# Expert output bias moved from the token groups to the expert tiles, and layer-norm statistics split from normalisation in a new step order

**Trace summary.** One profiled execution on the slowest core, in us unless ns is written; L12 is line 12 of the kernel. 1 busy time (PEld: TensorE's weight loads), 2 busy tenths in 40 slices (PEclk: granted clock), 3 DMA queues, 4 the chain that ended last, 5 costly groups with the idle time before them and its releaser, 6 DMA issues.

```text
span 1668.4 us, 32824 instructions
## 1 busy us (share of the span) xinstructions
PE 1308.4 (78%) x9934; PEld 1093.2 (66%) x9935; DVE 1007.3 (60%) x2297; ACT 540.3 (32%) x1121; POOL 674.7 (40%) x677
## 2 busy tenths in 40 slices
PE   3787852547878878797797868752999999999994
PEld 3787751435555655655565455531999999999994
DVE  6677761556687787878778784546344444444442
ACT  3454530113233151423314232340333333333331
POOL 5476751353434354544434351334122322232231
PEclk9898985768987978888797887775999999999997
DMA  7221114212122022223201200702677777767775
GB/s 184 62 48 41 49 38 76 39 26 39 26 39 39 26 39 41 60 38 63 38 25 25 38 26 13 240 26 71 208 196 205 193 192 197 207 191 193 201 202 143
DMA packets 152200, 158.65 MB, mean 95 GB/s; under 512 B 81226, under 2 KB 131016, under 8 KB 152072
## 3 DMA queue, kind: packets, MB, share of 16 engines
q1 hardware_dynamic: 133176, 132.18, 29.6%
q0 software_dynamic: 13584, 17.78, 6.4%
q10 hardware_dynamic: 5376, 7.87, 1.7%
HBM read 130.06 MB, written 31.92 MB: 97 GB/s over the span
## 4 chain that ended last, share of the span: by engine, by line
PE 54%; DVE 16%; issue 7%; POOL 6%; ACT 2%; DMA 1%; SPq 1%; POOLq 0%; DVEq 0%; ACTq 0%
PE banks_b L1065 12%; PE banks_a L636 8%; PE banks_a L1052 8%; PE banks_b L1052 7%; PE banks_a L799 6%; PE banks_a L719 3%; PE banks_b L739 2%; PE banks_b L815 2%; POOL t_rstd L2051 1%; DVE dlow L1481 1%; POOL rows_in L2058 1%; DVE more L1519 1%; PE banks_b L751 1%; POOL sc L2045 1%; PE banks_a L1040 1%
## 5 line engine op out<-in xcount | busy, mean ns | idle before, releaser
L1065 PE MATMUL banks_b<-w2high,hid_h 128*128 x568 | 166.2, 293 | 0.0
L1940 DVE COPY xsT<-banks_a 128x256 f32<-128x256 f32 x71 | 30.2, 425 | 221.1 <-PE banks_a L1040 221.1
L1065 PE MATMUL banks_b<-w2high,hid_l 128*128 x568 | 160.4, 282 | 0.0
L1065 PE MATMUL banks_b<-w2low,hid_h 128*128 x568 | 160.3, 282 | 0.0
L799 PE MATMUL banks_a<-late,wff 128*128 128x512 f32 x256 | 125.3, 652 | 21.4 <-DVE early L1376 21.4
L1100 ACT ACTIVATE hid<-banks_a,b1c 128x128 f32<-128x128 f32 x288 | 82.4, 369 | 181.5 <-PE banks_a L1052 181.5
L1052 PE MATMUL banks_a<-xsT,w1slot 128*128 128x128 f32 x1152 | 136.3, 277 | 3.8 <-DMA w1slot<-L_cond_exp_w 3.8
L2038 POOL TENSOR_TENSOR sc<-sc,smx 128x1024 f32<-128x1024 f32 x32 | 63.3, 1998 | 182.4 <-DVE smx L1454 182.4
L1052 PEld LDWEIGHTS banks_a<-xsT,w1slot 128*128 128x128 f32 x1152 | 133.6, 194 | 4.2 <-issue 4.2
L2160 POOL DMA_INDIRECT sums<-ys,idxc x71 | 111.1, 1564 | 56.2 <-POOL idxc L2157 51.5
L1052 PE MATMUL banks_b<-xsT,w1slot 128*128 128x128 f32 x1120 | 130.8, 275 | 0.0
(11 more groups left out here) (371 smaller groups left out, 3234.4 us busy)
## 6 DMA issues: line engine op xcount, KB each, us to landing
w1slot<-L_cond_exp_w SPq DMA_DIRECT2D x71, 1024.0 KB, 5.6
early<-fside_Bx16xSxS SPq DMA_DIRECT2D x64, 256.0 KB, 6.0
xs<-rows_in SPq DMA_DIRECT2D x71, 129.0 KB, 4.8
w2raw<-L_cond_exp_w SPq DMA_DIRECT2D x8, 1024.0 KB, 13.2
r_ins<-x SPq DMA_DIRECT2D x72, 64.0 KB, 2.1
early<-x1n SPq DMA_DIRECT2D x8, 512.0 KB, 4.6
sums<-xres SPq DMA_DIRECT2D x8, 512.0 KB, 3.6
x1n<-xmT ACTq DMA_DIRECT2D x36, 64.0 KB, 2.0
```

Source lines behind the costliest of these rows:

```text
L1065: last = mm(bank8(6 + k)[:, 0:D], h[:, k, f, :], w[:, bass.ds(e * FC + f, 1), :].rearrange("p a n -> p (a n)"), start=(f + n == 0), stop=( ...
```

**Starting point.**

| | before |
|---|---|
| median of 3 runs | 1668.42 us (1665.39 to 1669.65) |
| profiled execution: time, span | 1670.17 us, 1668.4 us |
| PE busy | 1308.4 us, 78% |
| DVE busy | 1007.3 us, 60% |
| POOL busy | 674.7 us, 40% |
| ACT busy | 540.3 us, 32% |
| mean granted TensorE clock | 0.864 |

**Task.**

```python
# adapter: x = LN(x + adapter(x)) * ln_gamma + ln_beta, and the attention layer normalises it again
x = _ln(src) * (1.0 + scale) + shift
...
# mixture of experts, 8 experts, 2 per token
h = layernorm(x); h = token_norm(h) * gamma + beta
gates, idx = jax.lax.top_k(softmax(h_flat @ router_w), TOPK); gates = gates / gates.sum(-1, keepdims=True)
hid = relu(einsum('nd,edf->nef', h_flat, exp_w1) + exp_b1)
eout = einsum('nef,efd->ned', hid, exp_w2) + exp_b2
y = einsum('ned,ne->nd', eout, combine)
return x + y
```

**Patch.** The steps C.ct and C.b2 go, with the combine matrix that VectorE built for them in C.ge. Instead the second bias of all experts is loaded once to all partitions (b2rows), and each expert tile adds its expert's row to its output before the gate factor. The layer-norm steps A.r1, B.r2 and D.r3 keep the statistics only; the normalisations become the steps A.n1, B.n3 and D.n4, and the second layer norm of A becomes A.s2 and A.n2. ORDER is a new list, with C.rk, A.bias and the steps of A at other places.

```diff
-ORDER = ["B.s0", "D.h3", "C.h4", "A.x1", "C.tok", "B.e0", "B.m0", "D.f1a", "D.f1b", "B.bias", "A.dn", "C.hf",
-         "B.t0", "A.ex", "C.lg", "B.s1", "C.ge", "A.up", "D.f1c", "B.e1", "C.ct", "B.p0", "B.m1", "C.b2", "A.r1",
-         "D.f1d", "C.rk", "D.f2a", "D.f2b", "A.bias", "B.t1", "D.r3", "B.p1", "C.hr", "B.o", "A.x2", "B.r2",
-         "A.q", "A.k", "C.scat", "A.v0", "A.v1"]
+ORDER = ["A.x1", "B.s0", "D.h3", "A.dn", "B.bias", "C.h4", "B.e0", "A.ex", "C.tok", "D.f1a", "D.f1b", "B.m0",
+         "D.f1c", "C.hf", "D.f1d", "A.up", "B.t0", "A.r1", "A.n1", "B.p0", "C.lg", "B.s1", "A.s2", "C.ge",
+         "B.e1", "B.m1", "D.f2a", "A.n2", "D.f2b", "B.t1", "D.r3", "B.p1", "C.hr", "D.n4", "B.o", "A.x2", "B.r2",
+         "A.bias", "C.rk", "B.n3", "A.q", "C.scat", "A.k", "A.v0", "A.v1"]
...
             def store_x(i):
-                sp.wait_ge(*ub.read(i + 2, "b21"))
+                sp.wait_ge(sem("xres_ready"), i + 1)
...
+            sp.wait_ge(*ua.filled(NG + 1, "r31"))
+            sp.dma_start(b2rows[:, :, :], t["L3_cond_exp_b2"].partition_broadcast(P)).then_inc(sem("b2_loaded"), 16)
...
-            def c_ct(i):
-                pe.wait_ge(sem("cmix_ready"), i + 1)
-                ub.wait_free(pe, i + 2, "ct")
-                for n in range(TT):
-                    last = nc.tensor.transpose(ub.bank("ct")[0:NE, n * P:(n + 1) * P], cmix[:, n, :], ident[:, :])
-                ub.fill(last)
-
-            def c_b2(i):
-                pe.wait_ge(*ub.read(i + 2, "ct"))
-                for k in range(2):
-                    ub.wait_free(pe, i + 2, f"b2{k}")
-                    for h in range(2):
-                        n = 2 * k + h
-                        last = mm(ub.bank(f"b2{k}")[:, h * D:(h + 1) * D], ctT[:, n * P:(n + 1) * P], b2e[:, :],
-                                  start=True, stop=True)
-                    ub.fill(last)
...
             def a_r1(i):
-                normalise(i, ua, ["r10", "r11"], "A", "l1", nrow, EPS)
-
+                stats_of(i, ua, ["r10", "r11"], "A", "l1", EPS)
+
+            def a_n1(i):
+                normalise(i, ua, ["r10", "r11"], "A", "l1", nrow)
+
+            def a_s2(i):
                 v.wait_ge(sem("x2_ready"), i + 1)
                 stats(i, "A", [x2row[:, n, :] for n in range(TT)], "l2", EPS)
+
+            def a_n2(i):
                 v.wait_ge(sem("l2_rstd"), i + 1)
...
-                for k, a in enumerate((gp, gd)):
-                    last = tt(cm[:, k, :, :], oh[:, k, :, :], a[:, :].unsqueeze(2).broadcast_to([P, TT, NE]), ALU.mult)
-                after(last, "gate_step", 5 * i + 5)
-                tt(cmix[:, :, :], cm[:, 0, :, :], cm[:, 1, :, :], ALU.add).then_inc(sem("cmix_ready"), 1)
...
-            def c_b2(i):
-                v.wait_ge(sem("xres_ready"), i + 1)
-                for k in range(2):
-                    v.wait_ge(*ub.filled(i + 2, f"b2{k}"))
-                    x = xres[:, 2 * k:2 * k + 2, :]
-                    ub.done(tt(x, ub.bank(f"b2{k}").rearrange("p (a d) -> p a d", a=2), x, ALU.add), f"b2{k}")
...
+                e = v.value_load(meta[0:1, 0, part(t_, 1)], min_val=0, max_val=NE - 1)
+                after(tt(ys[:, k, :], bank8(6 + k)[:, 0:D], b2rows[:, bass.ds(e, 1), :].rearrange("p a n -> p (a n)"), ALU.add),
+                      "y_biased", t_ + 1)
                 v.wait_ge(sem("info_kept"), t_ + 1)
-                ts(ys[:, k, :], bank8(6 + k)[:, 0:D], info[:, part(t_, 1), 1:2].rearrange("p a b -> p (a b)"), None, ALU.mult)\
+                ts(ys[:, k, :], ys[:, k, :], info[:, part(t_, 1), 1:2].rearrange("p a b -> p (a b)"), None, ALU.mult)\
```

More of the change, by code:

```diff
@@ L74 @@
          "C.h4": [("h40", "act", 1), ("h41", "act", 2)], "C.lg": [("lg", "dve", 1)],
-         "C.hr": [("hr0", "act", 2), ("hr1", "act", 3)], "C.rk": [("rk", "dve", 1)], "C.ct": [("ct", "dve", 1)],
-         "C.b2": [("b20", "dve", 1), ("b21", "dve", 2)]}
+         "C.hr": [("hr0", "act", 2), ("hr1", "act", 3)], "C.rk": [("rk", "dve", 1)]}
 for duo in range(2):
@@ L80 @@
     FILLS[f"B.p{duo}"] = [(f"cx{duo}", "act", 0)]
+READ_AT = {"A.r1": "A.n1", "B.r2": "B.n3", "D.r3": "D.n4"}
 def in_order(streams):
-    return [(u[0], u[1], u[2:], LAG[s[0]] - LAG[streams[0]]) for s in ORDER if s[0] in streams for u in FILLS.get(s, ())]
+    return [(u[0], u[1], u[2:], LAG[s[0]] - LAG[streams[0]], ORDER.index(READ_AT.get(s, s)))
+            for s in ORDER if s[0] in streams for u in FILLS.get(s, ())]
 A_UNITS, B_UNITS = in_order("AD"), in_order("BC")
@@ L123, in read @@
         who = self.units[self.at[name]][1]
-        return self.read_by[who], self.count(i, [u[0] for u in self.units if u[1] == who], name)
+        return self.read_by[who], self.count(i, [u[0] for u in sorted(self.units, key=lambda u: u[4]) if u[1] == who], name)
     def wait_free(self, pe, i, name):
@@ L137, in wait_free @@
                 before = max(here)
-                who = self.units[before[1]][1]
-                last[who] = max(last.get(who, before), before)
-        for back, j in last.values():
+                _, who, _, _, at = self.units[before[1]]
+                last[who] = max(last.get(who, (-99, 0, 0)), (before[0], at, before[1]))
+        for back, _, j in last.values():
             pe.wait_ge(*self.read(i + back if back else i, self.units[j][0]))
@@ L222, in build @@
         wrt = sb("wrt", [P, DC, NE])
-        b2e = sb("b2e", [NE, D])
         g1row, be1row, bvrow = (sb(n, [P, D]) for n in ("g1row", "be1row", "bvrow"))
@@ L269, in build @@
         gd, ge, gp = (sb(n, [P, TT]) for n in ("gd", "ge", "gp"))
-        cm = sb("cm", [P, TOPK, TT, NE])
-        cmix = sb("cmix", [P, TT, NE])
         pos = sb("pos", [P, TT, NE])
@@ L367, in build @@
         hspace = gsb("hrow", [P, TT * TOPK * DX])
-        ctT = gsb("ctT", [NE, GT])
         hrow = hspace[:, :].rearrange("p (n k d) -> p n k d", n=TT, k=TOPK)
@@ L377, in build @@
         w1slot = [sb(f"w1slot{k}", [P, DC, FF]) for k in range(2)]
+        b2rows = sb("b2rows", [P, NE, D])
         hid = sb("hid", [P, 2, FC, P])
@@ L523, in _ @@
             sp.dma_start(wrt[:, :, :], kview("L3_cond_router_w")).then_inc(sem("l3_loaded"), 16)
-            sp.dma_start(b2e[:, :], t["L3_cond_exp_b2"]).then_inc(sem("l3_loaded"), 16)
             def load_bias(i, duo):
@@ L676, in a_ex @@
             def a_ex(i):
-                pe.wait_ge(sem("wsel_ready"), i + 1)
                 ua.wait_free(pe, i, "ex")
                 wait_apart(pe, *ua.read(i, "dn"))
+                wait_apart(pe, sem("wsel_ready"), i + 1)
                 for b in range(GB):
@@ L857, in _ @@
                      "D.f2a": lambda i: d_f2(i, 0), "D.f2b": lambda i: d_f2(i, 1), "D.r3": d_r3,
-                     "C.h4": c_h4, "C.lg": c_lg, "C.hr": c_hr, "C.rk": c_rk, "C.ct": c_ct, "C.b2": c_b2}
+                     "C.h4": c_h4, "C.lg": c_lg, "C.hr": c_hr, "C.rk": c_rk}
             def setup_slots():
@@ L1022, in _ @@
             pe.wait_ge(sem("setup_read"), 8)
-            pe.wait_ge(sem("l3_loaded"), 32)
+            pe.wait_ge(sem("l3_loaded"), 16)
             rounds(steps, 1, "AB")
@@ L1068, in down @@
                 last.then_inc(sem("y_filled"), 1)
-            pe.wait_ge(*ub.read(NG + 1, "b21"))
+            pe.wait_ge(*ub.read(NG + 1, "rk"))
             pe.wait_ge(*ub.read(NG + 1, "hr1"))
@@ L1363, in stats, with halves, stats_of @@
                 ts(ve[s][:, :], mv[s][:, :, 1], eps, None, ALU.add).then_inc(sem(f"{tag}_var"), 1)
-            def normalise(i, u, units, s, tag, out, eps, before=None, lag=0):
-                srcs = [u.bank(units[n // 2])[:, (n % 2) * D:(n % 2 + 1) * D] for n in range(TT)]
+            def halves(u, units):
+                return [u.bank(units[n // 2])[:, (n % 2) * D:(n % 2 + 1) * D] for n in range(TT)]
+            def stats_of(i, u, units, s, tag, eps, lag=0):
                 def wait(n):
@@ L1370, in wait, with normalise @@
                         v.wait_ge(*u.filled(i + lag if lag else i, units[n // 2]))
-                stats(i, s, srcs, tag, eps, wait)
-                if before:
-                    before()
+                stats(i, s, halves(u, units), tag, eps, wait)
+            def normalise(i, u, units, s, tag, out):
                 v.wait_ge(sem(f"{tag}_rstd"), i + 1)
-                for n in range(TT):
-                    last = ts(out[:, n, :], srcs[n], mv[s][:, n, 0:1], rs[s][:, n:n + 1], ALU.subtract, ALU.mult)
+                for n, src in enumerate(halves(u, units)):
+                    last = ts(out[:, n, :], src, mv[s][:, n, 0:1], rs[s][:, n:n + 1], ALU.subtract, ALU.mult)
                     if n % 2:
@@ L1475, in b_r2, with b_n3 @@
             def b_r2(i):
-                normalise(i, ub, ["r20", "r21"], "B", "l3", n3row, EPS)
+                stats_of(i, ub, ["r20", "r21"], "B", "l3", EPS)
+            def b_n3(i):
+                normalise(i, ub, ["r20", "r21"], "B", "l3", n3row)
             def d_h3(i):
@@ L1488, in d_r3, with d_n4 @@
             def d_r3(i):
```

(54 more changed lines are left out.)

**Effect.** Change in run time: -7.8%.

The changed kernel takes 1538.65 us (median of 4 runs, 1535.27 to 1541.58), against 1669.04 us before: the ratio is 0.922, with a 95% interval of 0.9193 to 0.9247. It is faster by 130 us, twice what was forecast, and outside the range.

What follows compares the result with a forecast made beforehand. It took the rounds to be bound by a chain passing between engines, none saturated. Savings of 11.3 us a round less 3 us for new waits, 8.3 us over 8 groups, gave 66 us: 1603 us, range 1570 to 1645.

Steps and rivals of the forecast that it cites:

- 8.3 us a round, for 8 rounds: Rounds: 11.3 us of TensorE waits and bias products saved, less 3 us for new waits; 66 us over 8 groups.
- 3 us for new ones: Rounds: 3 us a round taken off the gain because the split steps may open small new waits.
- the wait for the combine matrix: TensorE in the rounds: this wait, 16.9 us or 2.4 us a group, goes with its step.
- the first feed-forward product's wait: TensorE in the rounds: the wait on the split rows ahead of this product stays; no gain counted.
- The bias products: TensorE in the rounds: 48 instructions, 13.9 us in all, are removed, 2.3 us a group.
- The router product's wait: TensorE waiting for scaled rows: 5.6 us a group falls to about 1 us, 4.6 us gained a round.
- The wait of the second feed-forward product: TensorE waiting for banks that A's normalisation reads: about 2 us a round goes, the product now coming well after A.n1.
- The filling and the draining, counted as rounds: Whole span before the expert stage: the gain of 8.3 us a round was applied over 8 groups, 66 us.
- The expert stage, hidden but for 0.5 us: Expert tiles: VectorE's added 0.43 us addition, 31 us over 71 tiles, hides in its idle time; last tile pays about 0.5 us.
- The way to the other side: A's row chain: A.x2 or A.ex waits 13 us a round longer, kernel about 1680 us; slower overall given 0.08.

Runs made afterwards that it cites:

- e1: Not a run: part of the kernel's step name B.e1 in ORDER; the new-order kernel with both bias steps kept right behind that step took 1652.53 us.

**Why the prediction missed the size.**

The direction was right and the size was not: 66 us were forecast, 130 us measured, 1538.65 us against 1570 as the lower end of the range. The main cause of the gain is the new order of the steps together with the splitting of statistics from normalisation. With these alone, and the group bias kept at a fitting place, the kernel took 1580.8 us (ratio 0.9486, 0.9466 to 0.9506), 85 of the 130 us. Both halves are needed: with the new places, but each normalisation right behind its statistics, the changed kernel took 1591.0 us and not 1538.65; the split in the old order was not run. The bias part alone, in the old order, took 1645.88 us, 20 us less than before. The rest, some 25 us, comes only where both are there.

**The term that was mis-sized: 8.3 us a round, for 8 rounds.** A full round fell from 98.3 to 83.3 us, by 15.0. The forecast added up the idle time of TensorE that would go, and the work that would go, and took both kernels' other matmuls to last as long as before. Idle time fell by 7.3 us a round, near the net 6 us that the forecast had (4.6, 2.4 and 2 us of waits less 3 us for new ones), but partly by luck: the wait for the combine matrix was worth 0.15 us a round and not 2.4, while the first feed-forward product's wait, which was to stay, fell from 4.1 to 1.3 us. The bias products took 2.0 us a round where 2.3 was forecast, and the transposes of the combine matrix, which were left out, 0.6. What the forecast put at nothing is that matmuls which both kernels execute became faster, 5.2 us a round: the mean granted clock of the full rounds rose from 0.84 to 0.89, and the router product, the up-projection and the first feed-forward product gained by it. That was to be read in the trace before: after the 4.5 us wait of the router product, the stretch from 803 to 818 us has a granted clock of 0.52, close to the lower of its two levels (1.2 GHz of 2.4), though TensorE is busy for 14.64 of its 15 us.

```profile
803.00:818.00 15.00, 14.64 (x99) 10.17 (x99) 11.59 (x36) 2.40 (x4) 3.76 (x2) 0.52 0.00 0
```

That this is a price of the waits is shown, not only argued. With idle time of the old kernel filled by matmuls whose results are thrown away, the router product took 1.95 to 2.02 us in the full rounds instead of 3.58, a round 93.3 us instead of 98.3, and the kernel 1634.44 us instead of 1665.96. The filling did not keep the clock up everywhere. In the four full rounds the 11.6 us from the start of the router product ran at 0.58, 0.97, 0.85 and 0.61 (windows of that kernel), against 0.50 in each of the four of the kernel before.

```profile
599.15:610.75 11.60, 11.24 (x92) 7.60 (x93) 10.39 (x28) 1.76 (x3) 3.27 (x2) 0.58 0.00 1
692.40:704.00 11.60, 8.20 (x96) 5.86 (x96) 10.68 (x28) 5.15 (x6) 3.69 (x2) 0.97 0.00 0
786.20:797.80 11.60, 9.70 (x96) 6.89 (x96) 10.46 (x28) 3.67 (x5) 3.46 (x2) 0.85 0.00 0
878.12:889.72 11.60, 11.24 (x93) 7.51 (x94) 10.66 (x28) 2.13 (x3) 3.64 (x2) 0.61 0.00 0
```

The Trainium skill, TensorE: Matmul & The Clock Gate, section "HAM oscillation — how this bites in real kernels", describes the same in a loop whose matmuls wait for a DMA: each wait throttles the engine again, and the next tile starts cold. Here the waits are for VectorE, and the trace agrees, by 0.50 behind the wait against 0.58 to 0.97 with most of the wait filled.

**The router product's wait, 5.6 us to about 1 us.** The mechanism was right. In the full rounds the wait was 4.5 us and is 0. The 5.6 was a mean over a window that had the draining in it, where one wait was 13.5 us; that one did not shrink, and is 26.2 us in the changed kernel. Of the two feed-forward pairs that the forecast put between the product and its producer, one (D.f1c) stands ahead of the producer in the new list; both now stand ahead of the product on TensorE.

**The wait for the combine matrix, 2.4 us in each group.** This was a mean that no round has. In four full rounds it was 0.6 us in all, and 11.75 us in the last group. Three waits of very different length (16.9 us in all, 11.7 the longest) were spread over seven groups. The bias part alone therefore left a full round at 98.7 us: the 3.0 us wait ahead of the second feed-forward product, for the banks that VectorE's normalisation of A reads, became 5.6 us. What it gave lay in the draining: 24.9 of the 27.9 us between the two profiled executions.

**The wait of the second feed-forward product, 2 us to 0.** It was 3.0 us in the full rounds and is gone. The forecast put this down to the distance of the step. It is the split as much: with each normalisation right behind its statistics at the new places, this wait was gone too, but VectorE then kept the banks of the second score product from TensorE for 11.7 us in every round, and the kernel took 1591.0 us, 52 more than with the split.

**The filling and the draining, counted as rounds.** Five intervals between the q products gave 75.8 us, the filling 16.7 and the draining 38.3. Only part of the last is the bias part, which alone shortened the draining by 24.9 us; the new order and the split alone shortened it by 20.1.

**The expert stage, hidden but for 0.5 us.** The addition did hide in the idle time of VectorE that the forecast named. The copies of the first and the last tile's rows are 467.4 us apart against 467.2. VectorE's busy time in the stage grew by 22.2 us only, since beside the 30.2 us of the addition the gate factor, which now reads the sum and not the bank, fell from 34.4 to 25.1 us (groups of the page after).

```profile
L1923 DVE COPY xsT<-banks_a 128x256 f32<-128x256 f32 x71 | 30.2, 425 | 137.0 <-PE banks_a L1024 137.0
...
L1947 DVE TENSOR_TENSOR ys<-banks_b,b2rows 128x256 f32<-128x256 f32 x71 | 30.2, 425 | 82.3 <-issue 43.5
```

The tail behind that last copy is 1.8 us longer, not 0.5. Why the rest of it is there was not tried.

**The way to the other side**, that A.x2 or A.ex would wait 13 us longer, did not come about: A.ex waits 1.9 us a round and the product of q 3.2 us, as before about 3.5. Its price was also too low by the forecast's own sum: 13 us more against a net gain of 8.3 a round gives about 1706 us, not 1680. But a wait of that size was near. With the two bias steps kept right behind B.e1, as in the old list, TensorE waited 12.2 us a round for the combine matrix, and the same order and split gave 13 us instead of 85 (1652.53 us).

**What to carry to other kernels.**

Where engines run fixed lists of steps, price a wait of TensorE at its own length and the slow matmuls behind it: compare one group at both speeds in the trace before (here the four matmuls of the up-projection took 1.98 us in the filling and 3.78 in the full rounds). Sum a change over full rounds, filling and draining apart, since a mean over a window that mixes them belongs to none. Work that is removed from an engine can come back as a longer wait at its next stop, as the 2.6 us a round did here in the old order; look which wait ends last. Cut a chain that waits for another engine in its middle into steps and put other work between, and then look for the step that the engine now reaches too early.

**What the runs showed of the hardware.**

A kernel became faster, 1665.96 to 1634.44 us, by 33 matmuls more in a round, whose results nobody reads.

In the draining of the changed kernel a multiplication of 128x16 on VectorE took 8.93 us, beside a subtraction of 128x2048 on GpSimd that took 8.94 us for its two instructions and began 0.04 us earlier; the next operation of VectorE, of the same shape, took 0.18 us (timelines of DVE and of POOL).

```profile
995.57 8.93 DVE L1512 TENSOR_TENSOR t_mul<-t_rstd,sty 128x16 f32<-128x16 f32 x1 [8.87 <-POOL t_rstd L2040]
1004.53 0.18 DVE L1513 SCALAR_TENSOR_TENSOR t_mm<-t_sum,t_mul 128x16 f32<-128x16 f32 x1
```

```profile
995.53 8.94 POOL L2130 TENSOR_TENSOR w2low<-w2raw,w2high 128x2048 fp32r<-128x2048 f32 x2
```

The Trainium skill, SBUF — State Buffer, section "SBUF: two separate sides", says that the two engines share a port pair as an exclusive lock, held for the whole instruction, and names a VectorE operation with two SBUF inputs, beside a GpSimd operation that reads SBUF, among those that take it. The rows agree that the small operation lasts while the large ones run. They differ in how long: it stands through both instructions of GpSimd, 4.49 and 4.48 us, and not only through the first.
